# A layer norm, bidirectional RWKV attention and expert FFN kernel: x is loaded ahead of the context, the statistics stand among the decay-matrix arguments, the second half's scaling moves to the sixth batch, and group 5's shared FFN runs ahead of the expert tiles

**Profile.** The page is one execution under the profiler, slowest core; times in us unless marked ns, Lnnn a source line. Parts: engine busy times, 40 slices in busy tenths (PEclk is TensorE's granted clock), DMA queues, the critical chain, the costliest instruction groups (busy, mean ns, idle before and its releaser), DMA issues.

```text
span 565.6 us, 15410 instructions
## 1 busy us (share of the span) xinstructions
PE 430.6 (76%) x4714; PEld 346.5 (61%) x4714; DVE 412.2 (73%) x1116; ACT 311.1 (55%) x571; POOL 321.7 (57%) x317
## 2 busy tenths in 40 slices
PE   5696705547555595685299999999999999998981
PEld 2285704447432463453188888888888888987661
DVE  2687989387687874876067878778787887886487
ACT  3375348763427776760066767566666676764320
POOL 4541220677777577776427567666665756666340
PEclk9897955766667886996689999999999999999996
DMA  8950021212242347428135444444433434211698
GB/s 218 282 132 2 15 82 38 77 54 90 86 137 84 116 134 209 154 73 160 50 62 96 85 89 91 86 93 82 92 71 78 83 75 78 54 35 34 274 385 233
DMA packets 111548, 61.76 MB, mean 109 GB/s; under 512 B 63475, under 2 KB 104657, under 8 KB 110448
## 3 DMA queue, kind: packets, MB, share of 16 engines
q1 hardware_dynamic: 102896, 43.85, 31.6%
q0 software_dynamic: 8576, 16.93, 10.2%
HBM read 24.53 MB, written 23.63 MB: 85 GB/s over the span
## 4 chain that ended last, share of the span: by engine, by line
PE 52%; DVE 18%; ACT 9%; POOL 8%; issue 8%; DMA 3%; SPq 1%; DVEq 0%; ACTq 0%
POOL sorted_rows L1525 8%; PE p_cy L714 5%; PE p_cy L713 5%; PE p_cy L715 4%; PE p_nd L696 3%; PE p_ga L696 3%; PE p_nd L698 3%; DVE stat L1024 3%; PE p_ga L698 3%; PE p_nd L697 3%; PE p_ga L697 3%; PE p_cy L696 2%; PE p_xT L576 2%; ACT xn L809 2%; PE p_cy L716 2%
## 5 line engine op out<-in xcount | busy, mean ns | idle before, releaser
L1534 POOL DMA_INDIRECT expert_out<-dens,ct x140 | 150.1, 1072 | 98.5 <-issue 67.5
L1525 POOL DMA_INDIRECT sorted_rows<-rows,slot x128 | 131.1, 1024 | 66.2 <-issue 44.2
L952 ACT ACTIVATE xn<-p_nd,vcol 128x256 f32<-128x256 f32 (+1 forms) x150 | 67.8, 452 | 58.3 <-PE p_nd L698 57.7
L1406 DVE SCALAR_TENSOR_TENSOR ex<-p_ga,vup,xn 128x256 f32<-128x256 f32 (+1 forms) x150 | 69.4, 463 | 30.4 <-PE p_ga L698 14.8
L714 PE MATMUL p_cy<-region,rows 128*128 x420 | 82.4, 221 | 0.2
L715 PE MATMUL p_cy<-region,rows 128*128 x420 | 81.7, 219 | 0.0
L713 PE MATMUL p_cy<-region,rows 128*128 x420 | 80.2, 220 | 1.6 <-DVE dens L1385 1.6
L1395 DVE SCALAR_TENSOR_TENSOR rows<-ex,rows 128x768 f16<-128x768 f32 (+1 forms) x75 | 68.0, 906 | 16.6 <-ACT rows L942 12.6
L942 ACT ACTIVATE rows<-ex 128x768 f16<-128x768 f32 (+1 forms) x75 | 59.9, 799 | 6.1 <-DVE ex L1406 3.9
L576 PE MATMUL p_xT<-identh,rows 128*128 128x128 f16 x128 | 15.7, 298 | 57.3 <-DVE rows L1101 52.5
L952 ACT ACTIVATE xn<-p_cy,vcol 128x256 f32<-128x256 f32 (+1 forms) x75 | 34.5, 460 | 36.2 <-PE p_cy L698 32.8
(11 more groups left out here) (332 smaller groups left out, 1267.7 us busy)
## 6 DMA issues: line engine op xcount, KB each, us to landing
region<-expert_out SPq DMA_DIRECT2D x8, 1024.0 KB, 12.6
ct<-in_ctx_dram SPq DMA_DIRECT2D x8, 512.0 KB, 5.6
acc<-in_x_dram SPq DMA_DIRECT2D x8, 512.0 KB, 7.4
rows<-rows SPq DMA_DIRECT2D x8, 512.0 KB, 3.9
out_dram<-acc SPq DMA_DIRECT2D x8, 512.0 KB, 4.5
wst<-in_L_ffn_We_dram SPq DMA_DIRECT2D x6, 384.0 KB, 4.0
region<-in_L_ffn_We_dram SPq DMA_DIRECT2D x6, 384.0 KB, 3.8
expert_out<-dens,ct POOLq DMA_INDIRECT x140, 2.5
```

The costliest lines, as they stand in the source:

```text
L952: nc.scalar.activation(tgl[:, k, 0:size(c)], p_tg[k][:, 0:size(c)], ACT.Gelu, scale=DOWN, bias=vcol[:, bass.ds(e * (2 * KR) + KR + k, 1)]) ...
L1406: nc.vector.scalar_tensor_tensor(thid[:, c % R, k, 0:size(c)], p_ta[k][:, 0:size(c)], vup[:, bass.ds(e * (2 * KR) + k, 1)], tgl[:, k, 0:si ...
L1525: pool.indirect_dma_start(out=sorted_d, out_offset=bass.IndirectOffsetOnAxis(ap=slot[:, k, j, m:m + 1], axis=0), in_=rows[:, k, j, m, :], ...
L1534: pool.indirect_dma_start(out=y_d, out_offset=bass.IndirectOffsetOnAxis(ap=tmeta[:, c, h, 1:2].bitcast(U32), axis=0), in_=tyo[:, c % R, h, ...
```

**Old kernel.**

| | before |
|---|---|
| median of 3 runs | 566.01 us (565.88 to 566.57) |
| the profiled execution's own time | 568.38 us |
| span of its profile | 565.6 us |
| busy: PE / DVE / POOL / ACT | 430.6 / 412.2 / 321.7 / 311.1 us |
| 0 to 36 us (decay matrices): busy PE / DVE / ACT / POOL | 24.5 / 20.2 / 14.6 / 20.9 us |
| 36 to 78 us (first half's attention) | 26.0 / 37.5 / 22.9 / 8.9 us |
| 78 to 199 us (routing, second half's attention) | 64.2 / 88.4 / 71.4 / 74.0 us |
| 199 to 281 us (routing, shared FFNs, the last scatters) | 50.5 / 48.1 / 40.2 / 58.4 us |
| 281 to 522 us (expert tiles) | 236.4 / 188.3 / 153.7 / 147.4 us |
| 522 to 562 us (last shared FFNs, totals) | 29.1 / 29.8 / 8.3 / 12.1 us |

**Reference program.**

```python
def birwkv(r, k, v, w, u):            # k = v = ctx, per channel, over the 64 steps
    # Af, Bf: sums over earlier steps of exp(w*(gap) + k) * v, and without v; Ab, Bb: over later steps
    cur = exp(u + k)
    return sigmoid(r) * (Af + Ab + cur * v) / (Bf + Bb + cur)

x = x + birwkv(layernorm(x), ctx, ctx, w, u)
h = layernorm(x)
ys = geglu(h @ Ws1 + bs1) @ Ws2 + bs2                    # shared FFN, hidden 256
w2 = softmax(top2((h @ Wr + br) / 1.5))                  # two of 12 experts
yr = sum over the two experts e of w2[e] * (geglu(h @ We1[e] + be1[e]) @ We2[e] + be2[e])   # hidden 384
out = x + ys + yr
```

**Modification.** The four x loads of the first half are issued ahead of the four context loads. In `mixing` all four statistics and the variance stand among the arguments, and ScalarE takes `exps` at steps 7, 9, 11 and 13 and the first guess at step 12; `ekv` moves behind the scaling. In the batches, VectorE's `variance(1)`, `scaling(1)` and `consts()` stand at batches 3, 5 and 6 (before: 4, 6 and 4), ScalarE's `guess(1)` at 4, and 12 of the second half's 32 exponentials (`straight(1, ...)`) stand ahead of `guess(2)`. The shared FFN of group 5 moves from behind the tiles to ahead of them.

```diff
@@ -296,9 +296,9 @@
 
         def ffns(g):
 
-            return {4: (0,), 5: (1,), 6: (2,), 7: (3, 4)}[g]
-
-        LATE = (5, 6, 7)
+            return {4: (0,), 5: (1,), 6: (2,), 7: (3, 4, 5)}[g]
+
+        LATE = (6, 7)
 
         def gelu(act, g, h, f):
             n = 4 * g + 2 * h + f
@@ -433,10 +433,10 @@
             def _(sp):
                 sp.dma_start(wu[0:T_LEN, :], w.rearrange("a b c -> (a b c)").partition_broadcast(T_LEN)).then_inc(wu_in, 16)
                 sp.dma_start(wu[T_LEN:P, :], u.rearrange("a b c -> (a b c)").partition_broadcast(T_LEN)).then_inc(wu_in, 16)
+                for g in range(HALF):
+                    sp.dma_start(acc[:, g * J:(g + 1) * J, :], xg_d[g, :, :, :]).then_inc(x_in[g], 16)
                 for k in range(HALF):
                     sp.dma_start(ct[:, k * J:(k + 1) * J, :], cg_d[k, :, :, :]).then_inc(c_in[k], 16)
-                for g in range(HALF):
-                    sp.dma_start(acc[:, g * J:(g + 1) * J, :], xg_d[g, :, :, :]).then_inc(x_in[g], 16)
                 sp.dma_start(vrow[0:E * 2 * KR, :], be1.rearrange("e (k p) -> (e k) p", p=P)).then_inc(sw_in, 16)
                 sp.dma_start(vrow[E * 2 * KR:NB, :], bs1.rearrange("(k p) -> k p", p=P)).then_inc(sw_in, 16)
                 sp.dma_start(b2f[0:E, :], be2).then_inc(sw_in, 16)
@@ -852,9 +852,10 @@
 
                 for i in range(NM):
                     mixes(i)
-                    if i in (3, 6, 9, 12):
-                        exps(0, (i - 3) // 3)
-                guess(0)
+                    if i in (7, 9, 11, 13):
+                        exps(0, (i - 7) // 2)
+                    if i == 12:
+                        guess(0)
                 for k in range(2, HALF):
                     straight(0, k * J, (k + 1) * J)
                 for k in range(2):
@@ -863,29 +864,29 @@
                     reciprocal(b)
                     if b == 3:
                         consts()
-                    if b == 5:
+                    if b == 4:
                         guess(1)
                     if b == 6:
                         for k in range(HALF):
                             exps(1, k)
+                straight(1, 0, 12)
                 guess(2)
 
                 normed(0)
                 high(0)
-                straight(1, 0, 5)
+                straight(1, 12, 17)
                 outx(0, 0)
-                straight(1, 5, 8)
+                straight(1, 17, 20)
                 outx(0, 1)
-                straight(1, 8, 16)
+                straight(1, 20, 26)
                 weigh(0)
                 guess(3)
                 normed(1)
                 high(1)
-                straight(1, 16, 20)
+                straight(1, 26, 29)
                 outx(1, 0)
-                straight(1, 20, 23)
+                straight(1, 29, TH)
                 outx(1, 1)
-                straight(1, 23, TH)
                 weigh(1)
                 reciprocal(8)
                 reciprocal(9)
@@ -989,10 +990,10 @@
                                             0.0, None, ALU.max).then_inc(gaps_done, 1)
                     dve.wait_ge(wu_in, 32)
                     for i in range(0, NM, 2):
-                        if i in (6, 10, 14):
-                            stats((i - 6) // 4)
+                        if i in (6, 8, 10, 12):
+                            stats((i - 6) // 2)
                         if i == 12:
-                            ekv(0, 2)
+                            variance(0, 0, TH)
 
                         if i >= 4:
                             dve.wait_ge(mixp_done, i - 3)
@@ -1260,11 +1261,10 @@
                         nc.vector.tensor_copy(table_[:, :, a:b + 1:b - a], p_tile[:, at_ + NF:at_ + NT].rearrange(
                             "p (r k) -> p r k", k=len(HALVES))).then_inc(tab_done, 1)
                 mixing()
+                scaling(0, 0, TH, 0, -1.0)
+                ekv(0, 2)
+                normed1(0)
                 ekv(0, 3)
-                stats(3)
-                variance(0, 0, TH)
-                scaling(0, 0, TH, 0, -1.0)
-                normed1(0)
                 normed1(1)
                 stats(HALF)
                 den(0)
@@ -1275,11 +1275,12 @@
                         den(b + 2)
                     if b < 3:
                         stats(HALF + b + 1)
-                    if b == 4:
+                    if b == 3:
+                        variance(1, 0, TH)
+                    if b == 5:
+                        scaling(1, 0, TH, TH, -1.0)
+                    if b == 6:
                         consts()
-                        variance(1, 0, TH)
-                    if b == 6:
-                        scaling(1, 0, TH, TH, -1.0)
 
                 stats(0, 1)
                 variance(2, 0, J)
@@ -1417,7 +1418,7 @@
                 dve.wait_ge(tab_done, TAB_DONE)
                 tiles(mybir.EngineType.DVE, tileE, 0, E - 1, tile)
 
-                due = {(6, 1): 0, (7, 0): 2, (7, 1): 3}
+                due = {(7, 0): 0, (7, 1): 2}
                 for n in LATE:
                     for h in range(2):
                         for f in range(KS):
@@ -1468,7 +1469,7 @@
                     nc.gpsimd.tensor_tensor(arg[:, i % 4, :, :], same[:, None, :].to_broadcast([P, MC, T_LEN]),
                                             wu[:, i * MC:(i + 1) * MC, None].to_broadcast([P, MC, T_LEN]),
                                             ALU.mult).then_inc(argp_done, 1)
-                    if i == 9:
+                    if i == 11:
                         ekv(0)
                 ekv(1)
```

**After the run.** The kernel now needs 1.0% less time.

| | before | after |
|---|---|---|
| median (6 runs each, same chip) | 566.34 us (565.88 to 566.72) | 561.04 us (558.12 to 563.32) |
| ratio after / before | | 0.9895, 95% interval 0.9867 to 0.9922 |
| the profiled execution's own time / span | 568.38 / 565.6 us | 561.26 / 559.5 us |

The account below looks back on a forecast made before the run. The prediction took all three changed places to lie on the chain that sets the end: 566.0 - 9 (front) - 0.5 (batches) + 0.5 (group 5's FFN) - 7.2 (tail), about 549.8 us; it predicted 550, between 545 and 557.

Parts of the forecast that it names:

- The first of the two waits: Decay matrices: VectorE's 5.89 us wait for x almost vanishes; its 4.31 us wait for the context's exponential leaves the matrix loop.
- The first batch of sums: Front: starts at about 26 instead of 32.4 us; the fourth batch gains about 9 to 10 us.
- The later context: Front: costs ScalarE a microsecond or two; waits swallowing the gain, plus FFN 5 late, give 568.4 us; slower 0.04.
- The batches: Moved constants, scaling and twelve early exponentials, mostly the same time elsewhere: gain 0 to 1 us, taken as 0.5.
- The front's gain: Attention, routing and scatters follow the fourth batch, and GpSimd waits before its last four groups: 9 us passes through.
- Group 5's FFN: Ahead of the first tile: its 9.6 us fit TensorE's 10.9 us of standing; 0.5 us of loss taken, up to 4 possible.
- The last total: Tail, VectorE losing four products and two additions: ends near 554.8 instead of 562.0 us, a gain of 7.2 us.
- The path of VectorE: Tail: six totals remain and bunch at the end, four of 2.4 us following the last FFN's additions at about 545.

**Why the prediction was wrong.**

The direction was right and the size was not: 550 us was forecast with a range of 545 to 557 us, 561.04 us was measured. Faster came true because VectorE's wait of 5.89 us for x and its wait of 4.31 us for the exponential of the context left the loop that makes the decay matrices, so the norm ahead of the first denominator was done 5.6 us earlier (ScalarE's half started at 30.55 instead of 36.13 us). With the front's changes alone the kernel ran at 0.9912 of the time of before, a gain of 5.0 us, and this is the main cause of the gain; with group 5's shared FFN moved alone it ran at 0.9962, 2.1 us.

Step by step:

- The first of the two waits should almost vanish and the second leave the matrix loop: right. Neither wait is left in the trace of the kernel after.
- The first batch of sums should start at about 26 instead of 32.4 us, and 9 us be won by the fourth batch: wrong, by about 4.5 us. The first batch started at 32.52 us, the fourth 4.7 us earlier. The sum had no term for the variance being slower at its new place. In the kernel before it took 1.2 us beside constants being written on GpSimd. Moved into the matrix loop it runs beside GpSimd's two-operand products, and took 7.2 us: four VectorE operations with two SBUF inputs each ended only when a GpSimd operation of 1.0 to 2.4 us ended. With the two products of exp(ctx) and ctx taken off GpSimd the variance took 1.9 us, the first batch started at 29.6 us, and the kernel took 557.42 us. The Trainium skill, SBUF — State Buffer, section Who interferes with whom, says that a VectorE instruction with two SBUF inputs contends with a GpSimd instruction that reads SBUF, and not with one that only writes it; the trace agrees (2.17 us beside a product, 0.2 us beside memsets). A smaller part of the miss is the order on VectorE: the first batch also needs the last product of exp(ctx) and ctx, which now stands behind half of the norm, and was held by it for 1.9 us after the last matrix. The later context, which I had named as the risk, did not show: the exponentials of the context started at 14.81, 16.71 and 18.97 us, ahead of the arguments that held the loop.
- The batches should gain 0.5 us: about right, 0.3 us between the fourth batch and the start of the second norm (31.5 us before, 31.2 us after).
- The front's gain should pass through the scatters: mostly. 5.0 us entered the scatters of the second half and 3.7 us came out in the profiled execution of the kernel after; with group 5's FFN left behind the tiles 4.6 us entered and 4.6 us came out, and with the products off GpSimd 7.0 and 6.9 us. The 1.3 us lie in GpSimd's scatters, which follow each other without a gap there: one took 2.08 us where most take 0.96, and another 2.09 us where the longest beside it before took 1.75. What lengthens single scatters in some executions was not tried. ScalarE's wait for a scatter, 5.87 instead of 3.09 us, is not the cause, as it was 5.93 us in the run with the products off GpSimd, which lost nothing.
- Group 5's FFN should fit into TensorE's 10.9 us ahead of the first tile, at a loss of 0.5 us: right, 0.1 us was lost.
- The last total should end near 554.8 instead of 562.0 us, and the end follow it, 7.2 us: wrong by 5 us, and in both halves. From the first shared-FFN product behind the tiles to the end the kernel before took 41.5 us and the kernel after 39.3 us.
  - The path of VectorE was priced with 1.2 us for each addition of a total. GpSimd makes its own totals at the same time, and four of VectorE's additions took 11.5 us instead of 4.9: the last total ended 35.4 us after the first product, where the forecast puts it at 30.7 us. With GpSimd's totals cut it ended after 29.3 us.
  - The bytes had no term at all. With GpSimd's totals cut the stretch stayed at 39.3 us although VectorE was done 5.3 us sooner, since the DMA engines were full nearly to the end (a share of 1.01 from 554 to 558 us of 560.4). Behind the tiles 8.4 MB of expert results are loaded at about 425 GB/s, which is 19.7 us, and 4.2 MB of output stored at about 290 GB/s, 14.5 us: together an estimated 34.2 us, against 36.7 us from the first such load's issue to the end in the kernel after, 36.7 us again with GpSimd's totals cut, and 39.1 us before. Only that difference of 2.4 us could be won without moving fewer bytes, and the change won it. With two groups' loads cut (2.1 MB less) and GpSimd's totals cut, the stretch fell to 34.3 us. The Trainium skill, DMA: Bandwidth & Descriptors, section Measured (HBM→SBUF, 128 partitions, SWDGE, issued from GpSimd), has 425 GB/s for a 16 MB load; the eight loads of 1 MB here, issued one after another from the sync engine, move at the same rate, 422 to 428 GB/s.

The profile before held both answers. Two of its own rows had VectorE operations stretched beside GpSimd ones, a total of 3.38 us and this 32-element product, shown with the GpSimd addition beside it:

```profile
74.07 1.25 DVE L1050 TENSOR_TENSOR lns<-lns 128x32 f32<-128x32 f32 x1
74.01 1.26 POOL L1505 TENSOR_TENSOR acc<-acc,rcp 128x512 f32<-128x512 f32 x1 [2.03 <-DVE rcp L1089]
```

And its DMA share was 1.0 from 530 to 550 us and still 0.87 in the last 4 us of the totals.

**What to carry to other kernels.**

Before a short two-operand VectorE operation is moved, look at what GpSimd does at the new place: beside GpSimd operations that read SBUF back to back its price is the rest of GpSimd's current operation, once for each such operation in the chain, and not the duration that it had elsewhere. Before compute is taken out of a closing stage, divide the bytes that the stage still moves by the rate that its own rows show; if that already fills it, the stage hardly shrinks. A second bound close beside the first, here VectorE's stretched totals beside the DMA engines, also explains why an experiment that removes only one of them can measure nothing.

**What the runs showed of the hardware.**

- Loads of the expert results and stores of the output go at different rates through the same DMA engines at full share: 422 to 428 GB/s while only loads run, 284 to 294 GB/s in the last microseconds of the stores. Just behind the loads, from 546.5 to 549 us of the kernel after, the stores went at 347 GB/s; why they slow down was not tried.
- GpSimd's operations are stretched by the same clash as well: an addition of a total that takes 2.35 us alone takes 3.2 us when VectorE's alternate with it, while VectorE's go from 1.2 to 3.3 us.
- TensorE's granted clock from 276 to 282 us, just ahead of and at the first tile, was 0.50 (the 1.2 GHz level) in the kernel before, where PE had stood idle for 10.9 us, and 1.00 (2.4 GHz) in the kernel after, where the FFN ran up to the tile. Tile matmuls followed each other at 0.21 us and at 0.11 us. The gain was small, since PE then stood 1.7 us for the second tile's load.
